# Two attention layers of a four-layer kernel: another order of maxima, values and output, and one projection where there were two

## The diff under test

In both layers TensorE does M0 ahead of Y, and T0 ahead of V4 and V5; in layer 2 F0 also moves ahead of E5 and F1 ahead of T0. The lists of ScalarE and VectorE follow. In layer 4, A1 projects queries and keys once each and the rotation reads the other half of the rows, as it already did in layer 2. The rule that interleaves the lists of two layers where they overlap places words between their neighbours rather than at the next one.

```diff
--- before.py
+++ after.py
@@ -89,10 +89,10 @@
 ORDER = [
     "A0 O0 F0 M0 F1 A1 A3 O1 E0 M1 F2 E1 F3 M2 Y E2 V0 V1 M3 E3 M4 F4 E4 V2 V3 M5 E5 F5 E6 M6 V4 V5 M7 E7 V6 V7 "
     "A2 T0",
-    "A0 O0 A1 O1 Y M0 E0 M1 E1 M2 E2 V0 V1 M3 E3 M4 E4 V2 V3 M5 E5 F0 V4 V5 F1 T0 A2",
+    "A0 O0 A1 O1 M0 Y E0 M1 E1 M2 E2 V0 V1 M3 E3 M4 E4 V2 V3 M5 F0 E5 F1 T0 V4 V5 A2",
     "A0 O0 F0 O1 A1 F1 F2 M0 F3 M1 F4 F5 M2 F6 F7 M3 E0 M4 E1 M5 E2 F8 V0 V1 M6 E3 E4 M7 E5 V2 V3 F9 T0 V4 V5 E6 "
     "E7 Y V6 V7 A2",
-    "A0 O0 A1 O1 F0 Y M0 R0 E0 M1 E1 M2 E2 V0 V1 M3 E3 M4 E4 V2 V3 M5 E5 F1 V4 V5 T0 A2",
+    "A0 O0 A1 O1 F0 M0 Y R0 E0 M1 E1 M2 E2 V0 V1 M3 E3 M4 E4 V2 V3 M5 E5 F1 T0 V4 V5 A2",
 ]
 
 AHEAD = {"A": 2, "M": 1, "R": 1, "T": 1, "E": 0, "F": 0, "V": 0, "O": -1, "Y": -1}
@@ -110,15 +110,15 @@
 ]
 SCALAR_ORDER = [
     "A0 F0 high load on E0 middle F2 E1 router E2 E3 scale F4 E4 E5 F5 tokens0 E6 tokens1 E7 oz A2 T0",
-    "load A0 on high E0 E1 middle E2 E3 E4 E5 F0 oz F1 T0",
+    "load A0 on high E0 E1 middle E2 E3 E4 F0 E5 F1 T0 oz",
     "load A0 F0 on F1 high F2 F3 middle F4 F5 F6 F7 E0 E1 router E2 E3 E4 E5 T0 E6 E7 oz",
-    "load A0 on F0 hidden high E0 choice E1 middle E2 E3 E4 E5 oz T0",
+    "load A0 on F0 hidden high E0 choice E1 middle E2 E3 E4 E5 T0 oz",
 ]
 VECTOR_ORDER = [
     "O0 M0 F1 rest A3 M1 mix0 M2 F3 sums mix1 gate M3 divide stats M4 finish scores0 in0 M5 scores1 in1 M6 M7 T0",
-    "stats O0 A1 M0 rest finish M1 M2 M3 M4 M5 F0 F1 T0 A2",
+    "O0 A1 M0 rest finish M1 stats M2 M3 M4 M5 F0 F1 T0 A2",
     "stats O0 F0 A1 F1 F2 rest M0 F3 M1 route_in F4 F5 M2 F6 F7 M3 M4 M5 route F8 M6 M7 F9 sum T0 finish A2",
-    "stats O0 A1 finish M0 R0 rest M1 M2 chosen M3 M4 M5 F1 T0 A2",
+    "O0 A1 M0 finish R0 stats M1 rest M2 chosen M3 M4 M5 F1 T0 A2",
 ]
 GPSIMD_ORDER = [
     "base values0 values1 x1 lowest products0 products1 rstd norm",
@@ -148,12 +148,17 @@
     tensor, own = ORDER[l].split(), order.split()
     if not set(own) & set(tensor):
         return [((i + 0.5) / len(own), l, word) for i, word in enumerate(own)]
-    at, out = 1.0, []
-    for word in reversed(own):
+    at, below, above = 0.0, [], []
+    for word in own:
         if word in tensor:
-            at = min(at, (tensor.index(word) + 0.5) / len(tensor))
-        out.append((at, l, word))
-    return out[::-1]
+            at = max(at, (tensor.index(word) + 0.5) / len(tensor))
+        below.append(at)
+    at = 1.0
+    for i, word in reversed(list(enumerate(own))):
+        if word in tensor:
+            at = min(at, below[i])
+        above.append(at)
+    return [((a + b) / 2, l, word) for a, b, word in zip(below, above[::-1], own)]
 
 
 def words(orders):
@@ -519,7 +524,7 @@
                     for b in range(BLK):
                         t = pe.transpose(tile[:, b * P:(b + 1) * P], B.xn[:, q, b * P:(b + 1) * P], ident)
                 if k == 1:
-                    for i, name in enumerate(["q1", "q2", "k1", "k2"] if l == 3 else ["q1", "k1"]):
+                    for i, name in enumerate(["q1", "k1"]):
                         t = mm(tile[:, i * S:(i + 1) * S], w(name), xT)
                 if k == 2:
                     for b in range(BLK):
@@ -975,19 +980,14 @@
             def rotate(m, q, s):
 
                 tile, done = full(dve, L, m, "A", 1)
-                if l == 3:
-                    for i, (b, table) in enumerate((("bq1", "cos"), ("bq2", "sin"), ("bk1", "cos"), ("bk2", "sin"))):
-                        t = dve.scalar_tensor_tensor(B.rt[:, i, :], tile[:, i * S:(i + 1) * S], w(b), w(table),
-                                                     ALU.add, ALU.mult)
-                else:
-                    low, high = slice(0, P // 2), slice(P // 2, P)
-                    for i, b in enumerate(("bq1", "bk1")):
-                        dve.scalar_tensor_tensor(B.rt[:, 2 * i, :], tile[:, i * S:(i + 1) * S], w(b), w("cos"),
-                                                 ALU.add, ALU.mult)
-                    for here, other in ((low, high), (high, low)):
-                        for i, b in enumerate(("bq2", "bk2")):
-                            t = dve.scalar_tensor_tensor(B.rt[here, 2 * i + 1, :], tile[other, i * S:(i + 1) * S],
-                                                         w(b)[here, :], w("sin")[here, :], ALU.add, ALU.mult)
+                low, high = slice(0, P // 2), slice(P // 2, P)
+                for i, b in enumerate(("bq1", "bk1")):
+                    dve.scalar_tensor_tensor(B.rt[:, 2 * i, :], tile[:, i * S:(i + 1) * S], w(b), w("cos"),
+                                             ALU.add, ALU.mult)
+                for here, other in ((low, high), (high, low)):
+                    for i, b in enumerate(("bq2", "bk2")):
+                        t = dve.scalar_tensor_tensor(B.rt[here, 2 * i + 1, :], tile[other, i * S:(i + 1) * S],
+                                                     w(b)[here, :], w("sin")[here, :], ALU.add, ALU.mult)
                 t.then_inc(done, 1)
                 read(dve, L, m, "A", 1)
                 rt = B.rt[:, :, :].rearrange("p (a r) t -> p a r t", r=2)
```

## The computation

```python
def _L1_attn_ref(x, qkv_w, qkv_b, out_w, out_b):          # layer 2
    q = _apply_rotary(q, rope)
    k = _apply_rotary(k, rope)
    scores = jnp.einsum('bhqd,bhkd->bhqk', q, k) * scale
    scores = jnp.where(causal_mask, -jnp.inf, scores)
    attn = jax.nn.softmax(scores, axis=-1)
    out = jnp.einsum('bhqk,bhkd->bhqd', attn, v)
...
def _L1_ffn_ref(x, w_gate, w_up, w_down):
    gate = jnp.einsum('bsd,hd->bsh', x, wg)
    up = jnp.einsum('bsd,hd->bsh', x, wu)
    h = jax.nn.silu(gate) * up
    return jnp.einsum('bsh,dh->bsd', h, wd)
...
def _rope_embed(x):                                       # layer 4, for q and for k
    cos, sin = _rope_cos_sin(S, D, x.dtype)
    x1 = x[..., :D // 2]
    x2 = x[..., D // 2:]
    rotated = jnp.concatenate([-x2, x1], axis=-1)
    return x * cos + rotated * sin
...
def _L3_ffn_ref(...):                                     # layer 4
    sel = jnp.argmax(action_probs, axis=-1)
    h = jax.nn.gelu(jnp.einsum('bsh,bhf->bsf', hidden_states, w1) + b1[sel][:, None, :], approximate=False)
    reasoned = jnp.einsum('bsf,bfh->bsh', h, w2) + b2[sel][:, None, :]
    out = reasoned @ Wo + bo
    return hidden_states + 0.3 * out
```

## Baseline

| | |
|---|---|
| median of three runs | 3793.11 us (3789.43 to 3795.24) |
| profiled execution, time and span | 3795.04 us, 3793.2 us |
| TensorE matmuls busy | 3384.3 us (89%) |
| VectorE, ScalarE, GpSimd busy | 2726.1 (72%), 1939.7 (51%), 1393.0 us (37%) |
| layer 2, 1450 to 1550 us: PE, DVE, ACT busy | 93.76, 68.89, 55.12 us of 100 |
| layer 4, 3400 to 3500 us: PE, DVE, ACT busy | 95.97, 73.25, 60.94 us of 100 |
| granted TensorE clock in both stretches | 1.00 |

### Its profile

How to read it: one execution, slowest core, us unless ns; L and a number is a source line. 1 busy time by engine, 2 the same in 40 slices (tenths; PEclk the granted TensorE clock), 3 DMA queues, 4 the chain that set the end, 5 groups by cost and what they waited for, 6 DMA issues and landing times. The chain is left out here.

```text
span 3793.2 us, 77067 instructions
## 1 busy us (share of the span) xinstructions
PE 3384.3 (89%) x28932; PEld 2484.0 (65%) x28932; DVE 2726.1 (72%) x5481; ACT 1939.7 (51%) x3233; POOL 1393.0 (37%) x1677
## 2 busy tenths in 40 slices
PE   2888888888899999998999999999999999999998
PEld 1555555555567777766777777777777776777776
DVE  5888888888856666665676666666666756777775
ACT  0555555555555555554444444444444445656655
POOL 8899999998721221221100110110011012222221
PEclk7999999999999999999999999999999999999999
DMA  2111111111123322221111111111111102222221
GB/s 73 49 51 51 51 47 47 47 48 49 46 60 89 88 70 69 66 70 54 38 47 41 47 47 33 35 36 41 32 35 41 35 26 67 72 75 75 72 74 48
DMA packets 369986, 203.00 MB, mean 54 GB/s; under 512 B 26960, under 2 KB 367056, under 8 KB 369488
## 3 DMA queue, kind: packets, MB, share of 16 engines
q1 hardware_dynamic: 347088, 181.29, 17.4%
q10 hardware_dynamic: 22528, 16.79, 1.5%
HBM read 28.10 MB, written 16.78 MB: 12 GB/s over the span
## 5 line engine op out<-in xcount | busy, mean ns | idle before, releaser
L1084 DVE TENSOR_REDUCE nm<-ring 128x4 f32<-128x1024 f32 (+1 forms) x896 | 1085.7, 1218 | 270.4 <-PE ring L506 253.5
L827 ACT ACTIVATE prob<-ring 128x1024 f32<-128x1024 f32 x896 | 912.9, 1030 | 589.2 <-PE ring L506 581.1
L506 PE MATMUL ring<-QS,KS 128*128 128x256 bf16 (+1 forms) x4096 | 591.4, 260 | 84.6 <-DVE acc L1138 29.9
L506 PE MATMUL ring<-KS,QS 126*128 126x256 bf16 x4096 | 595.5, 260 | 63.1 <-DVE nm L1084 31.4
L506 PE MATMUL ring<-xnT,w_even 128*128 128x256 f32 x2176 | 519.5, 385 | 32.4 <-DVE nm L1084 19.2
L506 PEld LDWEIGHTS ring<-QS,KS 128*128 128x128 bf16 x4096 | 353.3, 98 | 237.4 <-issue 59.1
L506 PE MATMUL pOZ<-prob,V 128*32 128x256 f32 (+1 forms) x8192 | 489.0, 358 | 19.6 <-ACT prob L827 19.6
L506 PE MATMUL ring<-constb_sb 128*128 128x256 bf16 x2048 | 479.2, 275 | 27.6 <-DVE nm L1084 13.3
L506 PEld LDWEIGHTS ring<-KS,QS 126*128 126x128 bf16 x4096 | 361.4, 98 | 198.5 <-issue 42.0
L506 PEld LDWEIGHTS ring<-xnT,w_even 128*128 128x128 f32 x2176 | 397.6, 191 | 106.1 <-DVE nm L1084 28.1
L1336 POOL TENSOR_TENSOR parts<-res,parts 128x512 bf16<-128x512 f32 x128 | 148.6, 1161 | 641.9 <-ACT parts L808 641.9
(11 more groups left out here) (175 smaller groups left out, 5212.2 us busy)
## 6 DMA issues: line engine op xcount, KB each, us to landing
QS<-parts SPq DMA_DIRECT2D x1152, 64.0 KB
KS<-parts SPq DMA_DIRECT2D x1152, 64.0 KB
xres<-xo SPq DMA_DIRECT2D x96, 128.0 KB, 1.9
x<-xres ACTq DMA_DIRECT2D x96, 128.0 KB, 2.0
x<-x_dram ACTq DMA_DIRECT2D x32, 128.0 KB, 2.1
QS<-nmT SPq DMA_DIRECT2D x256, 8.0 KB, 1.8
out_dram<-xo SPq DMA_DIRECT2D x32, 128.0 KB, 2.0
w_even<-w_dram SPq DMA_DIRECT2D x4, 505.0 KB, 3.7
```

Source lines behind the costliest of these rows:

```text
L506: return pe.matmul(out, lhsT, rhs, start=start, stop=stop, skip_group_check=loose)
L827: act.activation(B.prob[:, k % PROBS, :], tile[:, :], ACT.Exp, scale=SCALE).then_inc(done, 1)
L1084: dve.tensor_reduce(B.nm[:, b, h0:h0 + heads], tile[:, :].rearrange("p (h k) -> p h k", k=keys), AX.X, ALU.max, negate=True).then_inc(done, 1)
```

## Forecast, written ahead of the run

TensorE was taken to bound both layers, what counts being its waits. Layer 2's +26 us and layer 4's 0 us on 3793 gave 3819 us, lowered to 3815 us for overlapping waits; range 3775 to 3838 us.

## Measured

New time over old: 1.0181, so slower.

The changed kernel took 3861.12 us (3855.91 to 3867.75) against 3793.35 us: ratio 1.0181, 95% interval 1.0163 to 1.0199, slower by 67.8 us. The likeliest case of the forecast was 3815 us, its upper bound 3838 us.

What follows compares the result with a forecast made beforehand.

Steps and rivals of the forecast that it cites:

- likeliest case: Whole kernel: 3819 us from the sum of both layers, taken down a little for overlapping waits to 3815 us.
- this mechanism: Layer 2, ScalarE: four table loads a batch instead of two, 1.28 us each; 4.4 us until A0 may reuse F1's tile.
- The term of layer 2: Layer 2: O0 and A1 1.1 us later, 0.5 us back, net +0.8 us a batch, 32 batches: +26 us.
- 0.5 us was to come back: Layer 2, TensorE: M0 ahead of Y gives 0.5 us back, but the next batch's first exponential waits for the rotation.
- The step that failed: Layer 4: saved matmuls, the ended wait on the maxima and TensorE's new idle time cancel, 0 us.
- three terms of TensorE: Layer 4: A1 shorter by 1.0 us a batch, the 0.42 us maxima wait, and idling until the rotation is done.
- The two savings: Layer 4, TensorE: A1 takes about 1.0 us instead of 1.97, and the 0.42 us wait on the maxima.
- M0 was to start about 0.4 us sooner: Layer 4: M0 begins about 0.4 us sooner, after the rotation, with Y's 1 us still to do behind it.

## Looking back

### Why the kernel became slower by more than forecast

The forecast was 3815 us, slower by 22 us; the kernel took 3861.1 us, slower by 67.8 us. The direction was right, the size was a third of the measured one. (A batch is here the distance between two of ScalarE's copies of the sums; the other names are words of the order lists.)

**The main cause is in layer 2: the exponential E5 between the two gates doubles ScalarE's table loads.** With E5 put back ahead of both gates on TensorE and ScalarE, and nothing else, the kernel took 3800.3 us, 60.9 us less. The forecast named this mechanism: ScalarE must do a load, an exponential, another load and a gate (1.28 + 1.02 + 1.28 + 0.38 us) before A0, the transposes of a later batch's input, may reuse the second gate's tile. The trace shows just this chain, with gaps of 0.03 us at most, and TensorE waits 0.43 us before the values V5 and 1.03 us before A0. The Trainium skill has a rule that bears on it ("ScalarE: Activation LUTs", section "Table sets: the hidden batching unit": group activations by table set); here the trace agrees, with 2 x 1.28 us more of loads a batch. The run moved the exponential together with the loads, so that the loads cost and not the place of E5 is read from the trace: they are 2.56 us of the chain, and its two waits cost 1.81 us from start to start. The term of layer 2 was too small, for two reasons:

- The projection A1 was forecast 1.1 us later; from the scores M5 to A1 it was 1.24 us more (7.55 to 8.79 us). Of this 0.5 us was to come back, because M0 now stands ahead of the output Y, and the net was put at 0.8 us. Next to nothing came back: the first exponential of the next batch starts 6.54 us after A1 before and after, because the rotation, the copy of its result and a table load stand between them. From that exponential to M5 0.15 us was gained. Net 1.10 us, 34 us over 31 batches.
- Nine batches took about 1 us more still, 9.5 us in all. In each of them the granted clock fell to 0.50 of full speed once; its two levels are 2.4 and 1.2 GHz. Its mean was 0.93 from 1215 to 1340 us, against 1.00 there before the change. TensorE waited more in the changed layer (busy 88.8 us of 100 from 1450 to 1550 us, 93.8 before). In the five kernels measured with E5 between the gates, four to nine of the first 28 batches held such a fall; in the two with E5 back ahead of them none did. Why it fell in some batches and not in others that hold the same waits stays open. The forecast had no such term. Layer 2 lost 41.5 us in all, against 26 forecast.

**The step that failed is layer 4.** It was forecast as 0 us and lost 1.12 us a batch, 31.6 us. The forecast let three terms of TensorE cancel: the saved matmuls, a wait of 0.42 us on the maxima that would end, and new idle time before M0, the scores of the first maxima. Point by point:

- The two savings came true: the projection took 1.10 us for 1.97, and the 0.42 us before the output's transposes O0 are gone. The exchange of matmuls for a longer rotation was close to even. With four products and the old rotation put back, the new orders kept, the kernel took 3855.7 us and the batch 21.21 for 21.36 us.
- That TensorE would idle before M0 was right as well, 1.76 us by the trace. But M0 was to start about 0.4 us sooner, and counted from E4 (the fifth tile of exponentials) it starts 0.18 us sooner (11.37 for 11.55 us): the rotation grew from 1.66 to 2.65 us, by more than the projection shrank. And this idle time costs hardly anything: with Y back ahead of M0 it halved to 0.88 us and the kernel took 3860.7 us. What TensorE gained there it gave back in waits on the maxima, as VectorE's work behind the rotation had not moved.
- What was left out is VectorE's own order. The forecast summed TensorE's side alone and did not mention that VectorE's statistics (for the layer norm) and its remainder (queries and keys less their first bfloat16 parts) move. From O0 to E4 a batch grew from 13.02 to 14.62 us, while E4 to O0 shrank by 0.48 us. E4 takes the tile of the maxima M3, and in every kernel measured it began 1.24 to 1.25 us after VectorE began to read them. Of the 1.60 us, VectorE reached the choice of expert 1.03 us later after O0 (11.32 for 10.29 us), and the scaling within the choice took 0.58 us more. With VectorE's order of before put back, and M0 still ahead of Y, the kernel took 3840.0 us, 21.1 us less, and the batch 20.46 us.
- The 0.58 us are a meeting of two engines. VectorE scales eight probabilities of the expert choice; that takes 0.23 us when GpSimd's subtraction is not running, 0.61 us before the change, where it overlapped the last 0.6 us of the subtraction, and 1.19 us in the changed kernel, where both start at the same time and end within 0.05 us of each other. Swapping just statistics and remainder on VectorE, the same work in another order, brought it to 0.23 us, the batch to 20.52 us and the kernel to 3839.2 us. The Trainium skill describes such a wait ("SBUF — State Buffer", section "SBUF: two separate sides": VectorE and GpSimd share one pair of ports; a GpSimd operation, or a VectorE operation in a two-port mode, or one with two inputs in SBUF against a GpSimd operation that reads SBUF, holds it for the whole instruction, and the other is blocked). The trace agrees for the subtraction, 1.19 us for 0.23; in the swapped kernel GpSimd's normalising ran at the same time and did not lengthen the scaling. That the port pair is what the scaling waits for is argued, not shown.

Both repairs together gave 3771.2 us, 22.6 us under the kernel before (3793.8 us, measured beside it). So M0 ahead of Y and T0 ahead of V4 and V5 are not what cost in layer 2: what is left of the change there, which also holds F1 ahead of V4 and V5 and VectorE's new order, gives 0.75 us a batch (21.88 to 21.13). In layer 4 the repaired batch is still 0.23 us longer than before (20.47 for 20.24): E4 to O0 keeps its gain of 0.48 us, and O0 to E4 stays 0.71 us longer, as VectorE reaches the choice 0.68 us later than before the change. Which of the remaining edits that comes from was not tried, nor which of the moves gives the gain in layer 2.

### What to carry to other kernels

When an order list is changed, write down each engine's new sequence and look for function changes on ScalarE: a function put between two others of another table costs two loads, and where a matmul waits behind them they are on the path. Find the bound by stretches of the batch and not by the largest wait: here halving TensorE's idle time of 1.76 us was worth 0.1 us a batch, and a reordering on VectorE that left 1.36 us of that wait in place was worth 0.9 us. Moving a small producer (the statistics) also moves what GpSimd does later, and with it who meets whom.

### What the runs showed of the hardware

- A VectorE operation on one partition and eight values took 0.23, 0.61 or 1.19 us, by how much of a 1.15 us subtraction on GpSimd was still to run. Spans on GpSimd are rough, but in the two long cases it ends with the subtraction, and in the short one it is over before the subtraction starts.
- A table change cost 1.28 us and the issue around it: in the changed kernel the exponential ended at 1517.56, the load ran from 1517.59 to 1518.87, and the gate started at 1518.88.
- With longer waits of TensorE the granted clock fell to 0.50 once in nine of the first 28 batches of the layer, and eight of these took 23.9 to 24.0 us for 22.98; the ninth took 24.9 us, and the batch in its place was 0.7 us above the median before the change too.
